# Second layer of eight experts with the stationary and the moving operand exchanged, in a vision-transformer kernel on one core

## The chip, the core and the metric

The kernel runs on one core of a Trainium2 chip. Its engines are TensorE (PE, matrix products into the eight PSUM banks), VectorE (DVE), ScalarE (ACT), GpSimd (POOL) and SyncE (SP, which here only starts DMAs). Each engine has its own stream of instructions; they wait for each other by semaphores. The metric is the time of the whole program on the device in microseconds (us), lower is better.

## What is computed

One block of a vision transformer with a mixture of experts. Four sequences of 1024 tokens and a class token, each token 64 numbers. After an embedding and an attention layer (both untouched here) comes the part that the change is in, cut from the reference:

```python
gate_logits = xf @ Wg + bg                      # 8 experts
top_w, top_i = jax.lax.top_k(gate_logits, 2)
top_w = jax.nn.softmax(top_w, axis=-1)
w_dense = jnp.sum(jax.nn.one_hot(top_i, E) * top_w[..., None], axis=1)
for e in range(E):                              # D = 64, H = 256, E = 8
    h = jax.nn.gelu(xf @ W1[e] + b1[e], approximate=False)
    out = out + w_dense[:, e:e + 1] * (h @ W2[e] + b2[e])
```

Every expert is computed for every token, and the weight (zero for six of the eight) is applied afterwards. The result is added to the tokens.

## The kernel before

The program is written out by hand for each engine; the order in the code is the order on the engine. A first part (embedding, projections, attention; `attend(b)` of the four sequences b) is followed by the experts' part, `experts(b)` for b = 0 to 3. Each sequence is worked in eight steps u = 0 to 7, and a step has two of the 16 tiles of 128 hidden units:

- `hidden(b, u + 1)` (L1843) is the first layer of the next step: eight fp16 matmuls of 512 columns, four with `WA` and four with `WB` (the low half of the split weights; these use half the rows each and lie side by side in pairs). They fill PSUM banks 0 to 3 with two tiles of 128 units x 1024 tokens.
- ScalarE's `gelu` (L725, the instruction at L733) takes each tile to SBUF in fp32, into one of the eight places `hid(x)`.
- `beside_experts` or `beside_first` (L1934, L1908) puts one smaller piece of work between: the transposed norm or the gate of the next sequence, its transposed weights, the class token's share, and the two below.
- `outputs(b, u - 1)` (L1865) is the second layer. The stationary operand is W2 (`w2_sb`, 128 hidden units x 64 features, fp32), the moving operand is gelu's result (128 x 512 tokens, fp32). Four such matmuls a step: two tiles of hidden units, each for two halves of the tokens. `tile_at` orders the tiles so that the two of a step belong to two different experts, and these two write the upper and the lower 64 partitions of one bank (rows `64 * o`), side by side. A pair of experts p is complete after two steps: features by partition, tokens by column, in banks 4 and 5.

The weights lie by token, so for outputs with tokens in columns they must be spread over partitions: `spread_weights` (L1887) makes them with two matmuls against a 0/1 matrix `sel_sb` for each pair, ScalarE's `copy_spread` (L711) takes the two banks (6, 7) to SBUF, and VectorE's `term(b, p)` (L1199, the instruction at L1213) multiplies banks 4 and 5 by them, two instructions of 512 columns for each pair. GpSimd's `add_term` (L1415) adds the terms up in `esum` (1024 columns). At the end of a sequence `split_sum` (VectorE, L1168) splits the sum into two fp16 halves, `fold_sum` (TensorE, L1902) brings it back to tokens by partition with 32 matmuls of 64 columns (two with the halves of the sum, two with b2, for each of eight token tiles), and `add_tokens` (VectorE, L1175) adds it to `h_tok`. This happens in step 2 of the next sequence; for the last one it is written out at the end, where the last pair is folded in fp32 (L2022: stationary 128 x 128 fp32 of `eterm`, moving the 128 x 64 fp32 matrix `fold`).

Waits that matter: `outputs` waits until `term` has read the bank that it starts to overwrite (`term_ready`); `hidden` waits until gelu has read its banks; `gelu` waits until the place in the ring of eight is free.

Of the kernel before, what the change touches and what calls it, by code (L numbers as in the profile page):

```python
# [19 lines left out]
F16 = mybir.dt.float16  # L20
# [9 lines left out]
D = 64  # L30
SEQ = V * NP
# [12 lines left out]
XB = NBLK * 4 * V  # L44
OG = 128 // NF
# [4 lines left out]
def build(nc, x, cls_tok, wf, wqk, wv, beta, wg, bg, w1, b1, w2, b2,  # L50
          dft, ident, qtab, ktab, negmask, before, sel, out):
    ctx = ExitStack()
    with ctx:
# [19 lines left out]
        wspread = later(4 * SEQ, 2 * SEQ).rearrange("p (r n) -> p r n", r=2)  # L73

        last_split = wspread[:, 0, :].bitcast(F16).rearrange("p (g n) -> p g n", g=2)
# [7 lines left out]
        esum = later(own + 2 * AD + 2 * AE, SEQ)  # L83
        eterm = later(own + 2 * AD + 2 * AE + SEQ, SEQ)
        esplit = eterm.bitcast(F16).rearrange("p (g n) -> p g n", g=2)
# [8 lines left out]
        fold = sb("fold", [128, D])  # L94
        fold16 = sb("fold16", [128, D], F16)
# [54 lines left out]
        sel_sb = sb("sel_sb", [128, E // 2, 128], F16)  # L150
# [144 lines left out]
        first_done = sem("first_done")  # L295
        pair_done = sem("pair_done")
        spread_done = sem("spread_done")
        spread_copied = sem("spread_copied")
        term_ready = sem("term_ready")
        sum_ready = sem("sum_ready")  # L300
        sum_hi = sem("sum_hi")
        sum_lo = sem("sum_lo")
        last_first = sem("last_first")
        last_added = sem("last_added")
        last_hi = sem("last_hi")
        last_lo = sem("last_lo")
        fold_done = sem("fold_done")
# [26 lines left out]

        PAIRS = E // 2
# [47 lines left out]

        def outputs_of(x):

            return x // 2 - HID_RING // 2

        def tile_at(x):

            return 2 * (2 * (x // 4) + x % 2) + x % 4 // 2
# [79 lines left out]
        def _(sp):  # L471
# [26 lines left out]
            for g in range(2):  # L498
                sp.dma_start(sel_sb[64 * g:64 * g + 64, :, :], sel[0:64].rearrange("p (a m) -> p a m", m=128)).then_inc(ffn_w_landed, 16)
            for g in range(2):  # L500
                sp.dma_start(wgf[64 * g:64 * g + 64, :], wg).then_inc(gate_w_landed, 16)
# [13 lines left out]
            with sp.Fori(0, B - 1) as b:  # L515

                sp.wait_ge(tokens_done, b + 1)
                sp.dma_start(out[bass.ds(b, 1), 1:SEQ + 1, :].rearrange("a (i p) d -> p (a i) d", p=128),
                             h_tok[:, bass.ds(b * TILES, TILES), :]).then_inc(stored, 16)
            for k in range(2):  # L520
                sp.wait_ge(tokens_done, B + k)
                sp.dma_start(out[B - 1, 1 + 512 * k:513 + 512 * k, :].rearrange("(i p) d -> p i d", p=128),
                             h_tok[:, (B - 1) * TILES + 4 * k:(B - 1) * TILES + 4 * k + 4, :]).then_inc(stored, 16)
# [3 lines left out]
        def _(act):  # L527
# [93 lines left out]
            def split_weights():  # L621
                act.wait_ge(ffn_w_landed, 96)
# [88 lines left out]
            def copy_spread(b, p):  # L711
                act.wait_ge(spread_done, b * PAIRS + p + 1)
                if not (b == 0 and p < 2):

                    act.wait_ge(term_ready, 2 * (b * PAIRS + p - 1))
                nc.scalar.activation(wspread[:, p % 2, :], banks(6, 2), ACT.Copy).then_inc(spread_copied, 1)  # L716

# [7 lines left out]
            def gelu(b, x):  # L725

                n = tile_at(x % HT)
                act.wait_ge(hid_done, b * HT + x + 1)
                if not (b == 0 and x < HID_RING):

                    before = outputs_of(x)
                    act.wait_ge(pair_done if before % 2 else first_done, b * PAIRS + before // 2 + 1)
# [3 lines left out]
            def beside(b, u):  # L736

                if b == 0:
# [4 lines left out]
                    if u in (2, 4, 6, 7):  # L743
                        copy_spread(0, min(u // 2 - 1, 2) if u < 7 else 3)
# [17 lines left out]
                if u % 2 == 1:  # L762
                    copy_spread(b, u // 2)
# [15 lines left out]
        def _(dve):  # L779
# [10 lines left out]
            nc.vector.tensor_tensor(fold[:, :], ic[:, 0:D], ic[:, D:2 * D], ALU.add).then_inc(ident16_set, 1)  # L790
            nc.vector.tensor_tensor(fold16[:, :], ic[:, 0:D], ic[:, D:2 * D], ALU.add).then_inc(ident16_set, 1)
# [286 lines left out]
            def gate_weights(q):  # L1078
# [10 lines left out]
                nc.vector.tensor_copy(wcur[:, s, 0, 0:E], weights[:, s, :]).then_inc(w_ready, 1)  # L1089
                dve.wait_ge(w_ready, 2 * q + 1)  # L1090
                nc.vector.tensor_tensor(wcur[:, s, 1, 0:E], weights[:, s, :], wcur[:, s, 0, 0:E], ALU.subtract).then_inc(w_ready, 1)
# [76 lines left out]
            def split_sum(b):  # L1168

                dve.wait_ge(sum_ready, (b + 1) * (PAIRS - 1))  # L1170
                nc.vector.tensor_copy(esplit[:, 0, :], esum).then_inc(sum_hi, 1)
                dve.wait_ge(sum_hi, b + 1)
                nc.vector.tensor_tensor(esplit[:, 1, :], esum, esplit[:, 0, :], ALU.subtract).then_inc(sum_lo, 1)

            def add_tokens(b):  # L1175

                tokens = h_tok[:, b * TILES:(b + 1) * TILES, :]
                dve.wait_ge(fold_done, b + 1)
                nc.vector.tensor_tensor(tokens, ps[:, 6, :].rearrange("p (t d) -> p t d", d=D), tokens, ALU.add).then_inc(tokens_done, 1)
# [19 lines left out]
            def term(b, p):  # L1199

                dve.wait_ge(spread_copied, b * PAIRS + p + 1)
                dve.wait_ge(pair_done, b * PAIRS + p + 1)
# [888 lines left out]
```

## Time and profile before

| | us |
|---|---|
| median of 3 runs | 286.49 (286.02 to 288.01) |
| the profiled execution's own time | 286.21 |
| its span (first to last instruction) | 284.4 |
| TensorE busy | 257.3 (90% of the span) |
| VectorE busy | 188.2 (66%) |
| ScalarE busy | 184.6 (65%) |
| GpSimd busy | 121.3 (43%) |

### The profile page before, as it was taken

Reading aid. Unit: us, or ns where it says so; the run is one execution under the profiler, and the core shown is the slowest. Engines: PE = TensorE matmul, PEld = TensorE weight load, DVE = VectorE, ACT = ScalarE, POOL = GpSimd, SP = SyncE. Lnnn points to the kernel's source line nnn. Section 1 sums busy time; section 2 is a strip of 40 time slices with the busy share of each in tenths; the row PEclk is TensorE's granted clock in tenths of the full one; section 3 lists DMA queues with packets and bytes.
Section 4 is the critical chain, followed back from the end, with each engine's and each line's share of the span. In section 5 each row is a group of like instructions: output and inputs, shape, how many; then the busy total and the mean of one; then the engine's idle time right before and its main releaser. Section 6 shows DMA issues by size and latency. Waiting matters only on the chain.

```text
span 284.4 us, 6171 instructions
## 1 busy us (share of the span) xinstructions
PE 257.3 (90%) x2525; PEld 121.6 (43%) x2525; DVE 188.2 (66%) x366; ACT 184.6 (65%) x218; POOL 121.3 (43%) x90
## 2 busy tenths in 40 slices
PE   0788799999999998998989999899999999999995
PEld 0753343336555564664756333234223323224244
DVE  3156287667888877679789668867772566193156
ACT  0223444649869769679986786866677577774730
POOL 1011812497895883994902223530632123340300
PEclk9999999999999999999999999999999999999999
DMA  6999993504000400000000000001000010001001
GB/s 159 272 325 348 286 193 61 116 2 112 2 3 0 113 2 2 2 1 2 2 2 2 2 1 0 0 2 38 0 2 0 2 37 0 2 1 39 0 2 37
DMA packets 19271, 15.48 MB, mean 54 GB/s; under 512 B 8076, under 2 KB 17678, under 8 KB 19244
## 3 DMA queue, kind: packets, MB, share of 16 engines
q1 hardware_dynamic: 14596, 10.64, 16.2%
q10 hardware_dynamic: 4648, 4.46, 5.7%
q8 instruction: 20, 0.33, 0.5%
q14 instruction: 7, 0.06, 0.1%
HBM read 11.68 MB, written 1.05 MB: 45 GB/s over the span
## 4 chain that ended last, share of the span: by engine, by line
PE 58%; DVE 18%; ACT 9%; DMA 5%; issue 5%; SPq 2%; POOL 1%; DVEq 0%; ACTq 0%; POOLq 0%
PE ps L1878 13%; PE ps L1646 7%; PE ps L1858 7%; DMA xs<-x_dram 5%; PE ps L1448 4%; PE ps L1665 4%; PE ps L1860 4%; PE ps L1617 3%; DVE xs L1213 3%; ACT xs L664 2%; ACT xs L677 2%; PE ps L1672 2%; DVE mpart L990 2%; PE ps L1566 2%; DVE chosen L1067 1%
## 5 line engine op out<-in xcount | busy, mean ns | idle before, releaser
L1388 POOL TENSOR_TENSOR xs<-xs 128x1024 f16<-128x1024 f32 x24 | 51.2, 2150 | 17.1 <-ACT xs L677 15.6
L733 ACT ACTIVATE xs<-ps,b_sb 128x1024 f32<-128x1024 f32 x32 | 33.9, 1110 | 15.3 <-PE ps L1861 15.3
L1418 POOL TENSOR_TENSOR xs<-xs 128x1024 f32<-128x1024 f32 x10 | 23.7, 2370 | 42.8 <-DVE xs L1213 42.8
L1213 DVE TENSOR_TENSOR xs<-ps,xs 128x512 f32<-128x512 f32 x30 | 19.3, 685 | 29.2 <-PE ps L1878 20.4
L664 ACT ACTIVATE xs<-ps 128x1024 f16<-128x1024 f32 x32 | 33.3, 1041 | 6.4 <-PE ps L1646 6.0
L990 DVE TENSOR_REDUCE mpart<-ps 128x1 f32<-128x512 f32 x48 | 31.4, 689 | 6.4 <-PE ps L1617 6.4
L1858 PE MATMUL ps<-FA,WA 128*128 128x512 f16 x128 | 33.3, 381 | 1.7 <-ACT xs L677 1.3
L677 ACT ACTIVATE xs<-ps 128x1024 f32<-128x1024 f32 x32 | 33.4, 1043 | 1.9 <-POOL xs L1388 1.9
L1448 PE MATMUL ps<-xs,G 128*64 128x512 f32 (+1 forms) x160 | 31.4, 518 | 2.4 <-DMA xs<-x_dram 2.4
L1878 PE MATMUL ps<-xs,w_sb 128*64 128x512 f32 x128 | 30.8, 603 | 0.6 <-DVE xs L1213 0.6
L733 ACT ACTIVATE QA<-ps,b_sb 128x1024 f32<-128x1024 f32 x16 | 16.9, 1109 | 11.3 <-PE ps L1861 11.3
L1395 POOL TENSOR_TENSOR csum<-euler,csum 128x8 f32<-128x8 f32 (+1 forms) x5 | 7.6, 1530 | 38.0 <-DVE csum L1076 38.0
L1858 PEld LDWEIGHTS ps<-FA,WA 128*128 128x128 f16 x128 | 9.9, 97 | 29.4 <-issue 20.3
L1646 PE MATMUL ps<-QA,KA 128*128 128x512 f16 x64 | 19.1, 381 | 2.5 <-ACT xs L677 1.8
L733 ACT ACTIVATE QB<-ps,b_sb 128x1024 f32<-128x1024 f32 x16 | 16.9, 1110 | 5.8 <-PE ps L1861 5.8
L1617 PE MATMUL ps<-KA,QA 128*128 128x512 f16 x48 | 17.7, 382 | 2.1 <-DVE ckeyT L984 1.1
L1665 PE MATMUL ps<-Vh,xs 128*128 128x65 f16 x256 | 19.4, 194 | 0.0
L1665 PE MATMUL ps<-Vl,xs 128*128 128x65 f16 x256 | 19.4, 194 | 0.0
L1860 PE MATMUL ps<-FA,WB 64*128 64x512 f16 x64 | 19.3, 382 | 0.0
L1861 PE MATMUL ps<-parts,WB 64*128 64x512 f16 x64 | 19.3, 382 | 0.0
L1646 PE MATMUL ps<-QB,KB 128*128 128x512 f16 x64 | 19.0, 379 | 0.0
L716 ACT ACTIVATE xs<-ps 128x1024 f32<-128x1024 f32 x16 | 16.4, 1023 | 2.3 <-PE ps L1891 2.3
(240 smaller groups left out, 522.8 us busy)
## 6 DMA issues: line engine op xcount, KB each, us to landing
xs<-x_dram ACTq DMA_DIRECT2D x3, 1024.0 KB, 17.8
xs<-x_dram SPq DMA_DIRECT2D x3, 1024.0 KB, 19.0
w1f<-w_dram SPq DMA_DIRECT2D x2, 512.0 KB, 15.4
QB<-xs SPq DMA_DIRECT2D x6, 128.0 KB, 2.4
KB<-xs SPq DMA_DIRECT2D x6, 128.0 KB, 2.3
out_dram<-h_tok SPq DMA_DIRECT2D x3, 256.0 KB
wf_sb<-wf_dram SPq DMA_DIRECT2D x1, 630.0 KB
xs<-x_dram SPq DMA_DIRECT2D x1, 576.0 KB, 9.4
```

The source lines that it names most:

```text
L664: nc.scalar.activation(Phi[:, t % PART_RING, :], banks(2 * (t % 2), 2), ACT.Exp).then_inc(phi_done, 1)
L677: nc.scalar.activation(P32[:, t % P_RING, :], banks(2 * (t % 2), 2), ACT.Exp).then_inc(exp_done, 1)
L733: nc.scalar.activation(hid(x), banks(2 * (x % 2), 2), ACT.Gelu, bias=b1_sb[:, n:n + 1], scale=1.0 / WSCALE).then_inc(gelu_done, 1)
L990: nc.vector.tensor_reduce(mpart[:, i, k:k + 1], ps[:, 6 + k, :], AX_X, ALU.max).then_inc(side_free[k], 1)
L1213: nc.vector.tensor_tensor((eterm if p else esum)[:, part], ps[:, 4 + k, :], wspread[:, p % 2, part], ALU.mult).then_inc(term_ready, 1)
L1388: nc.gpsimd.tensor_tensor(Plo[:, t % PART_RING, :], P32[:, t % P_RING, :], Phi[:, t % PART_RING, :], ALU.subtract).then_inc(plo_done, 1)
L1448: last = nc.tensor.matmul(ps[64 * h:64 * h + 64, b % 2, n], G[:, q, a, :], blocks_of(b)[:, first + a:first + a + count, q, 32 * h:32 * h + ...
L1646: last = nc.tensor.matmul(ps[:, pair + k, :], KX[:, cols(b, 128 * t, 128)], QX[:, cols(b, 512 * k, 512)], start=(g == 0), stop=(g == 1))
L1665: last = nc.tensor.matmul(sum_tile(i), Phi[:, t % PART_RING, 128 * i:128 * i + 128], VX[:, bass.ds(b * TILES + t, 1), :], start=(t == 0 an ...
L1858: nc.tensor.matmul(ps[:, 2 * o + k, :], WA[:, at[o]:at[o] + 128], FA[:, cols(bb, 512 * k, 512)], start=True, stop=False)
L1860: nc.tensor.matmul(ps[:, 2 * o, :], WB[0:64, at[o]:at[o] + 128], FA[0:64, cols(bb, 0, 512)], start=False, stop=True)
L1878: last = nc.tensor.matmul(ps[64 * o:64 * o + 64, 4 + k, :], w2_sb[:, tile_at(x), :], hid(x)[:, 512 * k:512 * k + 512], start=(u % 2 == 0), ...
```

## The change

- `outputs(b, e)` now does one expert a step. The stationary operand is gelu's result (128 hidden units x 128 tokens, fp32), the moving operand is W2 (128 x 64, fp32). Two matmuls (the expert's two tiles of hidden units) for each of eight token tiles, 16 a step, into one bank (4 or 5, in turn) with tokens by partition. `tile_at` is gone: tiles are taken in order.
- `spread_weights`, `copy_spread`, `split_sum`, `fold_sum` and the matrices for them are gone. `weigh` (VectorE) multiplies one bank by the expert's weights, broadcast over 64 features, into a ring of two terms; `add_term` (GpSimd) adds each term of 512 columns to the tokens.
- b2's share comes from `bias_sum` (TensorE: eight fp16 matmuls of 64 columns in bank 6, for each sequence), added to the tokens by VectorE's `add_bias`. For one matmul instead of two, the weights' high and low parts stand twice in `wcur`, and SP moves the low half of b2 beside its high half with four small DMAs.
- At the end, the last expert's halves are weighed and added by VectorE and stored one after the other.
- `gate_power` and the `add_term`s keep one queue on GpSimd, with 31 additions of 512 columns where there were 10 of 1024.

```diff
-            def outputs(b, u):
-                pe.wait_ge(gelu_done, b * HT + 2 * u + 2)
...
-                for k in range(2):
-                    if u % 2 == 0 and not b == u == 0:
-                        pe.wait_ge(term_ready, 2 * (b * PAIRS + u // 2 - 1) + k + 1)
-                    for o in range(2):
-                        x = 2 * u + o
-                        last = nc.tensor.matmul(ps[64 * o:64 * o + 64, 4 + k, :], w2_sb[:, tile_at(x), :], hid(x)[:, 512 * k:512 * k + 512],
-                                                start=(u % 2 == 0), stop=(u % 2 == 1))
+            def outputs(b, e):
+                k = b * E + e
+                last_expert = k == B * E - 1
+                pe.wait_ge(gelu_done, b * HT + 2 * e + 2)
...
+                elif k >= 2:
+                    pe.wait_ge(term_ready, k - 1)
+                for i in range(TILES):
+                    bank = 4 + e % 2
+                    if last_expert and i >= TILES // 2:
+                        if i == TILES // 2:
+                            pe.wait_ge(term_ready, k)
+                        bank = 4
                     for o in range(2):
+                        n = 2 * e + o
+                        last = nc.tensor.matmul(ps[:, bank, D * i:D * i + D], hid(n)[:, 128 * i:128 * i + 128], w2_sb[:, n, :],
+                                                start=(o == 0), stop=(o == 1))
+                    if last_expert and i == TILES // 2 - 1:
+                        last.then_inc(last_half, 1)
+                last.then_inc(expert_done, 1)
+
+            def bias_sum(b):
+                if b == 0:
+                    pe.wait_ge(b2_moved, 64)
+                pe.wait_ge(wT_copied, b + 1)
                 for i in range(TILES):
-                    last = fold_parts(b, i, ps[:, 6, D * i:D * i + D], esplit, True, True)
-                last.then_inc(fold_done, 1)
+                    last = nc.tensor.matmul(ps[:, 6, D * i:D * i + D], weights_of_tile(b, i), B2A[:, i // 4, :], start=True, stop=True)
+                last.then_inc(bias_done, 1)
```

```diff
+            def add_bias(b):
+                dve.wait_ge(bias_done, b + 1)
+                dve.wait_ge(term_added, b * E + 1)
+                tokens = tokens_of_tiles(b, 0, TILES)
+                nc.vector.tensor_tensor(tokens, ps[:, 6, :].rearrange("p (t d) -> p t d", d=D), tokens, ALU.add).then_inc(bias_added, 1)
...
+            def term(b, e):
+                k = b * E + e
+                dve.wait_ge(expert_done, k + 1)
+                if k >= TERM_RING:
+                    dve.wait_ge(term_added, k - TERM_RING + 1)
+                weigh(b, e, 0, TILES, ps[:, 4 + e % 2, :])
+
+            def weigh(b, e, first, count, outputs):
+                w = weights[:, b * TILES + first:b * TILES + first + count, e].unsqueeze(2).broadcast_to([128, count, D])
+                nc.vector.tensor_tensor(eterm[:, e % TERM_RING, first:first + count, :], outputs.rearrange("p (t d) -> p t d", d=D), w,
+                                        ALU.mult).then_inc(term_ready, 1)
...
+            def add_term(b, e):
+                k = b * E + e
+                pool.wait_ge(term_ready, k + 1)
+                if e == 1:
+                    pool.wait_ge(bias_added, b + 1)
+                elif e:
+                    pool.wait_ge(term_added, k)
+                tokens = h_tok[:, b * TILES:(b + 1) * TILES, :]
+                nc.gpsimd.tensor_tensor(tokens, tokens, eterm[:, e % TERM_RING, :, :], ALU.add).then_inc(term_added, 1)
```

On TensorE, step 1 of the last sequence before the change. `FA`, `parts` are the normed tokens, `WA`, `WB` W1's halves, `xs` and `QA` places of gelu's results, `w_sb` is W2; a row gives the line, the operation, the output and the inputs, the output's partitions x columns of one matmul, and how many stand in a row:

```order
L1858 MATMUL ps<-FA,WA 128x512 x4
L1860 MATMUL ps<-FA,WB 128x512
L1861 MATMUL ps<-parts,WB 128x512
L1860 MATMUL ps<-FA,WB 128x512
L1861 MATMUL ps<-parts,WB 128x512
L1891 MATMUL ps<-w1f,sel_sb 128x512 x2
L1878 MATMUL ps<-QA,w_sb 64x512 x4
```

The same step after the change:

```order
L1810 MATMUL ps<-FA,WA 128x512 x4
L1812 MATMUL ps<-FA,WB 128x512
L1813 MATMUL ps<-parts,WB 128x512
L1812 MATMUL ps<-FA,WB 128x512
L1813 MATMUL ps<-parts,WB 128x512
L1837 MATMUL ps<-w_sb,QA 128x64 x16
```

The spread of the weights is gone, and four matmuls with 64 stationary and 512 moving columns have become 16 with 128 stationary and 64 moving columns.

On VectorE, the end of the program before the change (from the last full `term` on):

```order
L1213 TENSOR_TENSOR xs<-ps,xs 128x512 x2
L1274 TENSOR_TENSOR xs<-xs 128x1024
L1276 CAST xs<-xs 128x1024
L1278 TENSOR_TENSOR xs<-xs 128x1024
L1289 TENSOR_TENSOR xs<-ps,xs 128x512 x2
L1195 TENSOR_REDUCE scls<-ocls 4x64
L1197 TENSOR_TENSOR h_tok<-h_tok,scls 4x64
L1294 TENSOR_TENSOR h_tok<-ps,h_tok 128x256 x2
```

And after it:

```order
L1173 TENSOR_TENSOR xs<-ps,weights 128x512 x2
L1158 TENSOR_REDUCE scls<-ocls 4x64
L1160 TENSOR_TENSOR h_tok<-h_tok,scls 4x64
L1173 TENSOR_TENSOR xs<-ps,weights 128x256
L1237 TENSOR_TENSOR h_tok<-h_tok,xs 128x256
L1173 TENSOR_TENSOR xs<-ps,weights 128x256
L1237 TENSOR_TENSOR h_tok<-h_tok,xs 128x256
```

The addition and the split of the last sum are gone, and behind the last matmul stand a product and an addition of half a bank where there was an addition alone.

## Rows read from the trace of the kernel before

**Rows 1.** The page: busy time by engine, and TensorE's granted clock in 40 slices.

```profile
PE 257.3 (90%) x2525; PEld 121.6 (43%) x2525; DVE 188.2 (66%) x366; ACT 184.6 (65%) x218; POOL 121.3 (43%) x90
...
PEclk9999999999999999999999999999999999999999
```

**Rows 2.** Busy time by stretch (length, then each engine, then clock): the experts' second layer.

```profile
157.40:278.40 121.00, 117.66 (x792) 39.19 (x790) 73.32 (x133) 84.54 (x88) 35.27 (x20) 1.00 0.03 8
```

**Rows 3.** TensorE's waits from 157.4 us on: total, times, longest.

```profile
PE ps L1779 <- DVE xs L1091: 1.4, 2, 1.2
PE ps L1891 <- DVE logits L1064: 0.8, 2, 0.4
PE ps L1878 <- DVE xs L1213: 0.6, 1, 0.6
```

**Rows 4.** Timeline of TensorE, two steps: start, length of the group, line.

```profile
199.64 1.04 PE L1858 MATMUL ps<-FA,WA 128*128 128x512 f16 x4
...
200.61 0.39 PE L1860 MATMUL ps<-FA,WB 64*128 64x512 f16 x1
...
201.15 1.94 PE L1878 MATMUL ps<-xs,w_sb 128*64 128x512 f32 x8
...
203.02 1.04 PE L1858 MATMUL ps<-FA,WA 128*128 128x512 f16 x4
...
204.43 0.38 PE L1891 MATMUL ps<-w1f,sel_sb 64*128 64x512 f16 x2
...
204.74 1.94 PE L1878 MATMUL ps<-QA,w_sb 128*64 128x512 f32 x8
```

**Rows 5.** Timeline of matmuls and weight loads (PEld) in fp32 with few moving columns.

```profile
279.49 1.86 PEld L2022 LDWEIGHTS ps<-fold,xs 128*128 128x128 f32 x16
...
269.92 1.95 PE L1827 MATMUL ps<-w_sb,hcls 128*4 128x64 f32 x32
...
23.69 0.97 PEld L1477 LDWEIGHTS ps<-ic,parts 128*128 128x128 f32 x8 [0.81 <-issue]
...
49.44 1.16 PE L1477 MATMUL ps<-ic,parts 128*128 128x130 f32 x8
50.44 0.19 PE L1524 MATMUL ps<-WPh,xT 128*128 128x64 f16 x1
```

**Rows 6.** Durations of one weight load and one matmul at L2022 (minimum, median, maximum in ns).

```profile
L2022 PEld LDWEIGHTS ps<-fold,xs x16: 191/192/193, 279.5 to 281.2; 128*128 128x128 f32 x16
L2022 PE MATMUL ps<-fold,xs x16: 275/276/303, 279.5 to 281.2; 128*128 128x64 f32 x16
```

**Rows 7.** Timeline of TensorE: first row and end of a fold of 32 fp16 matmuls.

```profile
194.15 0.22 PE L1897 MATMUL ps<-fold,xs 128*128 128x64 f16 x2
...
195.08 0.17 PE L1772 MATMUL ps<-GA,FA 128*128 128x8 f16 x1
```

**Rows 8.** Timeline of TensorE: the first and the last of the second layer's matmuls.

```profile
157.43 1.94 PE L1878 MATMUL ps<-QA,w_sb 128*64 128x512 f32 x8
...
274.68 3.65 PE L1878 MATMUL ps<-xs,w_sb 128*64 128x512 f32 x16 [0.62 <-DVE xs L1213]
```

**Rows 9.** Timeline of VectorE: its last instruction, 256 columns.

```profile
281.54 0.42 DVE L1294 TENSOR_TENSOR h_tok<-ps,h_tok 128x256 f32<-128x256 f32 x1 [0.39 <-PE ps L2022]
```

**Rows 10.** The other engines in a step: gelu, a term, an addition (mean ns after busy us).

```profile
201.04 2.12 ACT L733 ACTIVATE QB<-ps,b_sb 128x1024 f32<-128x1024 f32 x2 [1.14 <-PE ps L1861]
...
L1213 DVE TENSOR_TENSOR xs<-ps,xs 128x512 f32<-128x512 f32 x30 | 19.3, 685 | 29.2 <-PE ps L1878 20.4
...
L1418 POOL TENSOR_TENSOR xs<-xs 128x1024 f32<-128x1024 f32 x10 | 23.7, 2370 | 42.8 <-DVE xs L1213 42.8
```

**Rows 11.** Timeline around a gate's ranks on VectorE, and the addition beside it.

```profile
172.88 2.36 POOL L1418 TENSOR_TENSOR xs<-xs 128x1024 f32<-128x1024 f32 x1 [4.91 <-DVE xs L1213]
...
172.73 0.23 DVE L1064 SCALAR_TENSOR_TENSOR logits<-ps,bg_sb 128x64 f32<-128x64 f32 x1
...
173.25 2.07 DVE L1067 TENSOR_TENSOR chosen<-logits,top 128x64 f32<-128x64 f32 x1
...
178.51 0.22 DVE L1076 TENSOR_REDUCE csum<-expd 128x8 f32<-128x64 f32 x1
```

More of the change, by code:

```diff
@@ L44 @@
 XB = NBLK * 4 * V
+TERM_RING = 2
 OG = 128 // NF
@@ L1290, in _ @@
+                    if u == 6 and b == B - 1:
+                        class_token()
+                    if u:
+                        term(b, u - 1)
+                    elif b:
+                        term(b - 1, E - 1)
+                    beside(b, u)
             class_token_sum()
             for k in range(2):
[L1292 to L1295 removed]
+                if k == 0:
+                    dve.wait_ge(last_half, 1)
+                    dve.wait_ge(term_added, B * E - TERM_RING)
+                else:
+                    dve.wait_ge(expert_done, B * E)
@@ L1428, in _ @@
                     rstd(N2 + 3, 128, TILES + 1)
-                for p in range(1, PAIRS - 1 if b < B - 1 else PAIRS - 2):
-                    add_term(b, p)
+                add_terms(b, 3, E)
+            gate_power(B)
+            add_terms(B - 1, 0, E - 1)
         @block.tensor
@@ L1821, in class_outputs @@
                 pe.wait_ge(hcls_gelu, 1)
-                pe.wait_ge(b2_lo, 1)
-                for g, W in enumerate((B2A, B2B)):
-                    nc.tensor.matmul(ps[0:B, 6, 0:D], weights_of(B), W[0:64, 0, :], start=(g == 0), stop=(g == 1))
+                nc.tensor.matmul(ps[0:B, 6, 0:D], weights_of(B), B2A[0:64, 0, :], start=True, stop=True)
                 for e in range(E):
@@ L1887, in spread_weights @@
-            def spread_weights(b, p):
-                for k in range(2):
-                    rows = slice(64 * k, 64 * k + 64)
-                    last = nc.tensor.matmul(ps[:, 6 + k, :], sel_sb[rows, p, :], weights_of(b)[rows, :], start=True, stop=True)
-                last.then_inc(spread_done, 1)
-            def fold_parts(b, i, to, parts16, start, stop):
-                for g in range(2):
-                    nc.tensor.matmul(to, parts16[:, g, 128 * i:128 * i + 128], fold16[:, :], start=(start and g == 0), stop=False, skip_group_check=not stop)
-                for g, W in enumerate((B2A, B2B)):
-                    last = nc.tensor.matmul(to, weights_of_tile(b, i), W[:, i // 4, :], start=False, stop=(stop and g == 1), skip_group_check=not stop)
-                return last
@@ L2014, in _ @@
             outputs(B - 1, HT // 2 - 1)
-            pe.wait_ge(spread_copied, B * PAIRS)
-            pe.wait_ge(last_lo, 1)
-            for i in range(TILES):
-                fold_parts(B - 1, i, ps[:, 6 + i // 4, D * i:D * i + D], last_split, i % 4 == 0, False)
-            for k in range(2):
-                pe.wait_ge(term_ready, 2 * B * PAIRS - 1 + k)
-                for i in range(4 * k, 4 * k + 4):
-                    last = nc.tensor.matmul(ps[:, 6 + k, D * i:D * i + D], eterm[:, 128 * i:128 * i + 128], fold[:, :], start=False, stop=(i % 4 == 3), skip_group_check=True)
-                last.then_inc(fold_done, 1)
 def _tables():
```

240 lines of the change are left out of this document (68 added, 172 removed).

## The prediction

> **What bounds the kernel now.** I read the busy time by engine first: TensorE is busy in 90% of the span, no other engine in more than 66%, and the granted clock is 0.9 or more in all 40 slices, so it is at the level of 2.4 GHz throughout [rows 1]. Then the stretch that the change is in, from the first matmul of the second layer at 157.4 us to the end of the last [rows 2]: in 121.0 us TensorE is idle for 3.3, while ScalarE works 84.5, VectorE 73.3 and GpSimd 35.3. The list of TensorE's waits names the idle time: 1.4 us for the gate's weights, 0.8 for the gate's logits to be read, 0.6 for a term [rows 3]. So this part is TensorE's work laid end to end, and what the change does to the time is what it does to TensorE's work, unless another engine falls behind the new pace.
>
> How a step is made up [rows 4]: the first layer takes 201.15 - 199.64 = 1.51 us, the second 203.02 - 201.15 = 1.87, the spread of the weights, every second step, 204.74 - 204.43 = 0.31.
>
> **The second layer, the largest term.** Before, a step has four matmuls, eight records, for 1.87 us. After, it has 16 matmuls of 128 stationary and 64 moving columns in fp32. The trace has this very shape: eight such matmuls fold the last pair at the end. Their 16 weight loads span 1.86 us, and one lasts 0.192 [rows 5, 6], so from one start to the next it is (1.86 - 0.19) / 15 = 0.111 us a record and 0.223 a matmul. Is that the load or the matmul? Two neighbours tell. With 4 stationary and the same 64 moving columns, 32 records take 1.95 us, at most 0.061 each; with 128 stationary and 130 moving columns the pace is again (0.97 - 0.19) / 7 = 0.111 [rows 5]. Doubling the moving columns costs nothing and taking the stationary ones away halves the price: 0.111 is the load of 128 fp32 columns, and 64 moving columns can't cover it. Sixteen matmuls make 32 x 0.1113 = 3.56 us. To this comes the turn to the next fp16 matmul: where it follows a row of eight such records it starts 50.44 - 49.44 = 1.00 us after their start, not 8 x 0.111 = 0.89 [rows 5], so 0.11 more. The bounds are 3.56 (turn hidden) and 3.67; I take 3.67, since that row has the same two kinds of matmul in succession, and since the 1.87 of before contains its own turn. The step grows by 3.67 - 1.87 = 1.80 us, and 32 of them by **57.6 us**. The arithmetic done is the same: before, two column groups worked side by side with long runs of 512 columns, which amortise each load; after, each load serves 64 columns.
>
> The Trainium skill has a rule on each side. "TensorE: Matmul & The Clock Gate", section "Step-by-step: what each phase is for", says that the next tile's weights are loaded while the present matmul runs. By itself that would hide the loads and give the 274 us of rival (1) in place of 331; the pace of 0.111 us above speaks against it for loads this long, and the Trainium skill's section "Weight-path perf modes" on the same page adds that the fast load is off for fp32. In the Trainium skill, "TensorEngine Tiling (Array Packing)", section "When to Use Tiling", advises swapping the operands and tiling by columns where the moving side has only 64: that is the form which this change leaves, and the rows above say the same.
>
> **What goes on TensorE.** The spreads: 16 x 0.31 = -5.0 us. Three folds in the steps: one takes 195.08 - 194.15 = 0.93 us for 32 fp16 matmuls [rows 7], so -2.8. The fourth stands behind the last matmul of the second layer, and is counted with the end. Coming in: `bias_sum` four times, eight fp16 matmuls at 0.93 / 32 = 0.029 and a turn of 0.1, 0.33 each, +1.3. The class token's bias has one matmul less, nothing. Together **-6.5 us**.
>
> **The waits.** TensorE will be later by 1.8 us in each step, and what it waited for comes at VectorE's, ScalarE's and GpSimd's pace. ScalarE: two gelus in 2.12 us [rows 10] and one smaller copy in a step of 1.51 + 3.67 = 5.2. VectorE: one product of a bank instead of two on every second step, the same 32 in all at 0.69 us [rows 10]; I price the new form (weights broadcast from SBUF) at the same, since it reads the same bank. GpSimd: 31 additions of 512 columns, by half of the 2.37 us for 1024 [rows 10] about 1.2 each, one in 5.2 us. No engine comes near. The waits of rows 3 have a step of slack more, or their reason is gone (bank 6 with its spread weights), so I take off all of the idle time: **-3.3 us**. If all of it came back, it would be 3.3 us on top; this is the upper bound.
>
> The chain that could fall behind is the gate's: `gate_ranks` took from 172.73 to 178.73 us, with one instruction of 0.23 drawn out to 2.07 beside an addition of GpSimd [rows 11]. On VectorE it stands between two terms. `outputs(b, e)` waits for the term of e - 2, which is two steps, 10.4 us, before; ranks, one term and the late start of the term behind make 6.0 + 0.7 + 1 = 7.7. That holds. SP's new DMAs of b2 are four small ones that are queued behind the attention's moves and needed only at step 2; SP starts nothing else between. The first part of the program, up to 157 us, loses two constants on VectorE and two small DMAs, and I price it at nothing: what hides there is TensorE's and the input's own work; half a microsecond either way.
>
> **The end.** Before, from the last matmul of the second layer (274.68 + 3.65 = 278.33 [rows 8]) to the span's end it is 6.1 us: split, fold, product, fp32 fold, addition, store. After, it is a product of 256 columns and an addition, each 0.42 by the last instruction of before [rows 9], 0.1 for the semaphores, and the store, 284.40 - 281.96 = 2.44: **3.4 us**. The class token's sum and the first half lie beside the last four token tiles' matmuls, which take 1.8 us.
>
> **The sum.** The stretch from 157.43 to 278.33 is 120.9 us. 120.9 + 57.6 - 6.5 - 3.3 = 168.7, so the last matmul ends at 326.1; with the end 329.5 us of span. The profiled execution took 286.21 us with a span of 284.4, 1.8 outside it: 331.3. Its own time lies 0.3 below the median of the runs, so I forecast **331 us**, 15% slower than before. With the turn hidden, 31 x 0.11 less, 328; with all waits back, 335.
>
> **Rivals.** (1) The loads hide, and 64 moving columns set the pace. Then 32 records at 0.061 are 1.95 us, the same as the 1.94 of now, so the step stays, the 6.5 and 3.3 us are gained and the end is shorter by 2.7: 286.5 - 12.5 = 274, faster. (The Trainium skill's pull-ahead of loads, named above, is this mechanism.) It decides if a load of 128 fp32 columns takes less than the matmul before it. Against it stand both fp32 rows at 0.111, whatever the moving columns; for it only that those rows are short. 2 in 100. (2) The gate's chain reaches TensorE: VectorE's ranks and products fall more than a step behind in each of three rounds, because each of 31 additions holds VectorE's short instructions up (the 2.07 us in rows 11). The price is one to two microseconds a round, 335 us; it decides once ranks, weights and two terms take more than 10.4 us. 13 in 100. (3) Load and matmul don't overlap at all when both operands come fresh from SBUF in this order: 0.111 + 0.061 a record, 5.5 us a step, 116 us instead of 57.6: 390. Against it is that the same happens in the eight matmuls of before at 0.111. 2 in 100. (4) The turn costs nothing, 328 us: 18 in 100. The forecast itself, 330 to 333, has 64, and 1 is left for a mixture in which the loads are half hidden.
>
> **Range and chances.** (4) and the forecast and the larger part of (2) are to be in it, with half a microsecond or so for the first part: 327 to 337. A change within 1% is about what the measurement can't tell from none. Faster by over 1% is rival (1), 0.02; slower by over 1% all the others, 0.97; within 1% would take that mixture, 0.01.
>
> **What would show it.** In the profile after, the new line of `outputs` should have 1024 records of matmuls, a start every 0.111 us and a group of 32 in 3.6 to 3.7; the step from one first layer to the next should be 5.2 us with TensorE's share at 93% or more of the span, its weight loads busy nearly all through the stretch, and ScalarE and VectorE idle for nearly half of each step, waiting for TensorE. If the records stand 0.06 apart, rival (1) holds; if TensorE shows idle time ended by VectorE at the gate's transposed weights or at `outputs`, rival (2). The prediction is wrong if the price of a record isn't that of the eight at the end, for instance because pairs that accumulate in one place or banks that are being read by VectorE make it another.

## The result and the profile after

| | before | after |
|---|---|---|
| median of 4 runs | 286.25 us (286.01 to 288.01) | 330.55 us (329.45 to 333.00) |
| ratio of the runs | | 1.156, 95% interval 1.152 to 1.160 |
| profiled execution, its span | 286.21, 284.4 us | 333.00, 331.0 us |

The change makes the kernel 44.3 us slower; 331 us was forecast, in a range of 327 to 337. Later the changed kernel ran four times more, with a median of 331.58 us (ratio 1.161, 1.156 to 1.167).

The page of the changed kernel, against [rows 1]: busy time by engine, and the granted clock in 40 slices.

```profile
PE 306.1 (92%) x3148; PEld 215.5 (65%) x3148; DVE 180.6 (55%) x357; ACT 170.3 (51%) x202; POOL 136.2 (41%) x111
...
PEclk9999999999799999999999999999999999999998
```

TensorE's weight loads (PEld) are busy for 215.5 us where it was 121.6; VectorE and ScalarE have less to do than before, GpSimd more. The clock has one dip in the first part, which is taken up below.

The stretch of the second layer, against [rows 2] (length, busy time of PE, PEld, DVE, ACT, POOL, clock, DMA):

```profile
160.50:327.80 167.30, 167.24 (x1463) 134.99 (x1461) 66.35 (x130) 69.97 (x72) 50.96 (x41) 1.00 0.03 6
```

In 167.3 us TensorE is idle for 0.06, and the list of its waits, whose longest are in [rows 3], is empty here. One step on TensorE, against [rows 4] (start, length, line):

```profile
203.72 3.79 PE L1837 MATMUL ps<-w_sb,QA 128*128 128x64 f32 x32
207.34 1.03 PE L1810 MATMUL ps<-FA,WA 128*128 128x512 f16 x4
...
208.84 3.79 PE L1837 MATMUL ps<-w_sb,QB 128*128 128x64 f32 x32
```

From the second layer's start to the next first layer it is 207.34 - 203.72 = 3.62 us where it was 1.87, and from one second layer to the next 5.12. The new matmuls last what those at L2022 lasted [rows 6]: median 275 ns, and 192 for a load.

```profile
L1837 PEld LDWEIGHTS ps<-w_sb,QA x256: 186/192/192, 160.5 to 313.1; 128*128 128x128 f32 x128
L1837 PE MATMUL ps<-w_sb,QA x256: 275/275/323, 160.5 to 313.2; 128*128 128x64 f32 x128
```

VectorE and GpSimd have the new work in the size that was assumed, and wait for most of the step (busy us, mean ns, idle time before them and what ended it; against [rows 10]):

```profile
L1366 POOL TENSOR_TENSOR h_tok<-h_tok,xs 128x512 f32<-128x512 f32 x31 | 40.0, 1289 | 100.6 <-DVE xs L1173 100.6
L1173 DVE TENSOR_TENSOR xs<-ps,weights 128x512 f32<-128x512 f32 (+1 forms) x33 | 22.2, 673 | 79.4 <-PE ps L1837 79.0
```

The end, against [rows 8, 9]: the last group of the second layer, then VectorE's product and addition of the last half.

```profile
320.43 7.31 PE L1837 MATMUL ps<-w_sb,xs 128*128 128x64 f32 x64
...
327.77 0.42 DVE L1173 TENSOR_TENSOR xs<-ps,weights 128x256 f32<-128x256 f32 x1 [0.59 <-PE ps L1837]
328.23 0.43 DVE L1237 TENSOR_TENSOR h_tok<-h_tok,xs 128x256 f32<-128x256 f32 x1
```

The last matmul ends at 327.74, and 3.3 us later the span does. Before it was 6.1.

Where the 46.8 us between the two profiled executions (333.00 - 286.21) are:

| part | before | after | difference | forecast |
|---|---|---|---|---|
| up to the first matmul of the second layer | 157.43 | 160.52 | +3.1 | 0 |
| from there to the end of the last | 120.9 | 167.2 | +46.3 | +47.8 |
| to the end of the span | 6.1 | 3.3 | -2.8 | -2.7 |
| outside the span | 1.8 | 2.0 | +0.2 | 0 |

The difference of 3.1 us in the first part is not what separates the two kernels; the experiments below show where it comes from.

### The profile page after: what moved, and what is told of

Its sections match the earlier page's. It is cut to its first block, busy times and chain, and to the rows that moved or that the text cites. A ratio compares the mean times of both kernels' runs of the same rounds, so it can differ in the third digit from the quotient of the medians.

```text
span 331.0 us, 7431 instructions
## 1 busy us (share of the span) xinstructions
PE 306.1 (92%) x3148; PEld 215.5 (65%) x3148; DVE 180.6 (55%) x357; ACT 170.3 (51%) x202; POOL 136.2 (41%) x111
## 4 chain that ended last, share of the span: by engine, by line
PE 77%; ACT 7%; DVE 6%; DMA 5%; issue 3%; SPq 2%; POOL 1%; DVEq 0%; ACTq 0%; POOLq 0%
PE ps L1837 36%; PE ps L1810 8%; PE ps L1600 6%; PE ps L1812 5%; DMA xs<-x_dram 5%; PE ps L1619 4%; PE ps L1402 4%; PE ps L1571 3%; ACT xs L642 2%; ACT xs L655 2%; PE ps L1626 1%; DVE mpart L954 1%; PE ps L1520 1%; PE ps L1764 1%; PE ps L1431 1%
## 5 line engine op out<-in xcount | busy, mean ns | idle before, releaser
L1366 POOL TENSOR_TENSOR h_tok<-h_tok,xs 128x512 f32<-128x512 f32 x31 | 40.0, 1289 | 100.6 <-DVE xs L1173 100.6
L1173 DVE TENSOR_TENSOR xs<-ps,weights 128x512 f32<-128x512 f32 (+1 forms) x33 | 22.2, 673 | 79.4 <-PE ps L1837 79.0
L1837 PEld LDWEIGHTS ps<-w_sb,xs 128*128 128x128 f32 x512 | 58.3, 192 | 3.6 <-issue 3.4
L1837 PE MATMUL ps<-w_sb,xs 128*128 128x64 f32 x512 | 60.1, 276 | 0.0
L655 ACT ACTIVATE xs<-ps 128x1024 f32<-128x1024 f32 x32 | 33.3, 1040 | 1.9 <-POOL xs L1330 1.9
L1837 PEld LDWEIGHTS ps<-w_sb,QA 128*128 128x128 f32 x256 | 29.2, 192 | 3.0 <-issue 3.0
L1837 PEld LDWEIGHTS ps<-w_sb,QB 128*128 128x128 f32 x256 | 29.2, 192 | 2.0 <-issue 1.7
L1837 PE MATMUL ps<-w_sb,QA 128*128 128x64 f32 x256 | 30.3, 276 | 0.0
L1837 PE MATMUL ps<-w_sb,QB 128*128 128x64 f32 x256 | 30.3, 276 | 0.0
L1571 PE MATMUL ps<-KA,QA 128*128 128x512 f16 x48 | 18.1, 391 | 3.5 <-DVE mpart L941 2.2
L1402 PEld LDWEIGHTS ps<-xs,G 128*64 128x64 f32 x160 | 10.5, 136 | 14.3 <-issue 10.6
```

The lines of the kernel that those rows point to most:

```text
L655: nc.scalar.activation(P32[:, t % P_RING, :], banks(2 * (t % 2), 2), ACT.Exp).then_inc(exp_done, 1)
L1366: nc.gpsimd.tensor_tensor(tokens, tokens, eterm[:, e % TERM_RING, :, :], ALU.add).then_inc(term_added, 1)
L1402: last = nc.tensor.matmul(ps[64 * h:64 * h + 64, b % 2, n], G[:, q, a, :], blocks_of(b)[:, first + a:first + a + count, q, 32 * h:32 * h + ...
L1571: nc.tensor.matmul(ps[:, 6 + k, :], QA[:, b * SEQ + 128 * i:b * SEQ + 128 * i + 128], KA[:, b * SEQ + 512 * k:b * SEQ + 512 * k + 512], st ...
L1837: last = nc.tensor.matmul(ps[:, bank, D * i:D * i + D], hid(n)[:, 128 * i:128 * i + 128], w2_sb[:, n, :], start=(o == 0), stop=(o == 1))
```

## Experiments

### Twice the moving columns

```diff
-    last = nc.tensor.matmul(ps[:, bank, D * i:D * i + D], hid(n)[:, 128 * i:128 * i + 128], w2_sb[:, n, :],
-                            start=(o == 0), stop=(o == 1))
+    last = nc.tensor.matmul(ps[:, bank, 128 * (i % 4):128 * (i % 4) + 128], hid(n)[:, 128 * i:128 * i + 128],
+                            w2_sb[:, 2 * e:2 * e + 2, :].rearrange("p n d -> p (n d)"), start=(o == 0), stop=(o == 1))
```

> The changed kernel with 128 moving columns in each matmul of the second layer instead of 64 (both W2 tiles of the expert side by side; it computes something else in the second layer, the number of matmuls and of weight loads stays 512 and 1024 records). My theory, that the load of 128 fp32 stationary columns sets the pace at 0.111 us a record and covers the moving columns: the time stays at 330 us, a group of 32 records stays at 3.6 us. Rival, the moving columns set or add to the pace (0.053 us more for each of 1024 records): 385 us. Rival, each load and its matmul run one after the other: also about 385.

Two token tiles now write the same place of the bank, so the result is another; the stationary operands are the same. Measured: 331.20 us, one run (span 329.1). The step on TensorE (start, length, line):

```profile
200.64 3.84 PE L1837 MATMUL ps<-w_sb,QA 128*128 128x128 f32 x32
204.32 1.03 PE L1810 MATMUL ps<-FA,WA 128*128 128x512 f16 x4
```

The group takes 204.32 - 200.64 = 3.68 us for twice the columns, 0.06 more than with 64. So the moving columns are covered by the load, up to 128 of them, and both rivals (385 us) are out.

### Half of the stationary columns

```diff
-    last = nc.tensor.matmul(ps[:, bank, D * i:D * i + D], hid(n)[:, 128 * i:128 * i + 128], w2_sb[:, n, :],
+    last = nc.tensor.matmul(ps[0:64, bank, D * i:D * i + D], hid(n)[:, 128 * i:128 * i + 64], w2_sb[:, n, :],
```

> The changed kernel with only 64 stationary columns in each matmul of the second layer (half of the tokens' outputs are left out, the number of matmuls stays). Theory of the load: a record falls from 0.111 to about 0.06 us, a group of 32 records from 3.6 to about 1.9, the whole to 276 to 282 us, if no other engine takes over. Rival, a fixed price for each fp32 record (issue, or the write to PSUM): 330 us, as before.

Measured: 285.46 us, one run. The step, and what TensorE waited for in the second part (total, times, longest):

```profile
202.62 2.08 PE L1837 MATMUL ps<-w_sb,xs 128*64 128x64 f32 x32
204.63 1.04 PE L1810 MATMUL ps<-FA,WA 128*128 128x512 f16 x4
```

```profile
PE ps L1733 <- DVE xs L1057: 4.0, 3, 1.7
PE ps L1716 <- DVE h_tok L1142: 2.0, 1, 2.0
```

The loads of this line (minimum, median, maximum in ns):

```profile
L1837 PEld LDWEIGHTS ps<-w_sb,QA x256: 132/138/138, 157.2 to 269.6; 128*64 128x64 f32 x128
```

The group takes 2.01 us, 0.063 a record, with the same number of instructions: no fixed price of a record stands behind the 0.111. The price goes with the stationary columns. The load's own record lasts 138 ns instead of 192, 54 less where the pace fell by 48, which fits the load; but the matmul's record became shorter by as much (222 ns for 275), so the records alone don't part the load from other work that goes with the stationary columns. With 64 stationary and 64 moving columns a record costs about what the moving columns alone cost in [rows 5] (0.061). The time came out 3.5 us above the range that I gave for it, since TensorE now waits 6.0 us for VectorE: 4.0 for the gate's weights and 2.0 for `add_bias`, which has to read bank 6 before the next transposed norm is written there. The first is rival (2) of the prediction, present in a step of 3.5 us and absent in one of 5.1; steps between were not tried.

### Half of the matmuls

```diff
-    for o in range(2):
-        n = 2 * e + o
-        last = nc.tensor.matmul(..., w2_sb[:, n, :], start=(o == 0), stop=(o == 1))
+    n = 2 * e
+    last = nc.tensor.matmul(..., w2_sb[:, n, :], start=True, stop=True)
```

> The changed kernel with every second matmul of the second layer left out (only the first of an expert's two tiles of hidden units). Theory, TensorE's work laid end to end is the time: 32 x 1.78 = 57 us less, 273 us, with a step of 3.35 us that ScalarE's 2.1 to 3.1 us still fit under. Rival, VectorE's and GpSimd's chain (gate, terms, additions) is close behind: 280 us or more, with waits of TensorE for VectorE.

Measured: 286.81 us, one run. TensorE's waits in the second part:

```profile
PE ps L1733 <- DVE xs L1057: 5.6, 3, 2.2
PE ps L1716 <- DVE h_tok L1142: 2.3, 1, 2.3
```

A group of 16 records takes 1.84 us (201.27 to 203.11), half of 3.62 and a little, as the theory says, but the kernel is 14 us above the 273. Of these, 7.9 us are waits for VectorE, 3.1 are in the first part (below), and a part of the rest is likely the clock, granted at 0.7 in a slice of the second part and in the last one. The rival is right here: once a step is down to 3.3 us, VectorE's chain is what comes next.

### The first part as it was

```diff
+            nc.vector.tensor_tensor(fold[:, :], ic[:, 0:D], ic[:, D:2 * D], ALU.add).then_inc(ident16_set, 1)
+            nc.vector.tensor_tensor(fold16[:, :], ic[:, 0:D], ic[:, D:2 * D], ALU.add).then_inc(ident16_set, 1)
...
+                sp.dma_start(sel_sb[64 * g:64 * g + 64, :, :], sel[0:64].rearrange("p (a m) -> p a m", m=128)).then_inc(ffn_w_landed, 16)
```

> The changed kernel with the two constants on VectorE and the two loads of the 0/1 matrix put back (unused), so that the first 157 us are as they were before the change. In the profile of the changed kernel the first matmul of the second layer started 3.1 us later than before, with TensorE's clock granted at half for some us at 87 to 91. If that comes from the small shift which these instructions' absence makes: 327 to 328 us in every run, mean clock 0.999, and the first such matmul at 157.4. If it is a matter of the changed second part or of chance: 329.5 to 333 as the changed kernel, mean clocks 0.992 to 0.997.

Measured: 329.80 us median of 4 (329.56 to 330.24), mean clocks 0.997 to 0.999, the first matmul of the second layer at 157.64 in the profile. The start is that of the first forecast, the time that of the second. But 327 to 328 was too low for either cause: the profiled run of 333.0 less 3.1 is 329.9. The kernel as changed was run again beside the fp16 runs below:

> The changed kernel itself once more, for its spread: its four runs were 329.45 to 333.0 with mean clocks of 0.997 and 0.992, those with the first part as before 329.56 to 330.24 with 0.997 to 0.999. If the first part's small shift costs, runs of 331.5 and 333 come again; if it was chance, 329.5 to 330.5.

It gave 329.62, 331.50, 331.66 and 334.03 us, and in its profile (the run of 329.62) the first matmul stands at 157.19, without any part being put back. So the change doesn't always bring what happened in the first profile, and the kernel before, in fp16, shows it too (below). The traces show what it is. VectorE, and the matmul that waits for its copy, in the profile of the changed kernel that took 333.0 us:

```profile
84.33 2.68 DVE L891 TENSOR_TENSOR nt<-n,nt 128x512 f16<-128x512 f32 x1
86.94 0.16 DVE L941 COPY mpart<-ps 128x8 f32<-128x8 f32 x1
```

```profile
87.15 1.03 PE L1571 MATMUL ps<-KA,QA 128*128 128x512 f16 x2 [1.68 <-DVE mpart L941]
```

and in the run of 329.62 us of the same kernel:

```profile
83.89 0.68 DVE L891 TENSOR_TENSOR nt<-n,nt 128x512 f16<-128x512 f32 x1
85.07 0.17 DVE L941 COPY mpart<-ps 128x8 f32<-128x8 f32 x1 [0.50 <-PE ps L1500]
```

```profile
85.30 0.61 PE L1571 MATMUL ps<-KA,QA 128*128 128x512 f16 x2 [0.26 <-DVE mpart L941]
```

The same instruction, beside a row of four subtractions of GpSimd, 2.1 us each, takes 0.68 or 2.68 us. Where it is short the row takes 8.9 us, and where it is long 8.4: one of the two engines waits for the other. In all eleven profiles of this study VectorE's instruction starts 6.24 to 6.26 us after the row does, in the short case and in the long one, so what decides lies below what the profile resolves.

In the long case TensorE stands still for 1.68 us (1.15 of the 2 us from 86 to 88) where it was 0.26, and here its clock falls behind that, from the level of 2.4 to that of 1.2 GHz (length, busy time of PE, PEld, DVE, ACT, POOL, clock):

```profile
86.00:88.00 2.00, 0.85 (x3) 0.30 (x4) 1.30 (x3) 1.54 (x2) 0.47 (x1) 0.75 0.00 0
88.00:90.00 2.00, 2.00 (x11) 0.90 (x10) 2.00 (x3) 0.07 (x1) 0.00 (x0) 0.50 0.00 0
90.00:92.00 2.00, 2.00 (x34) 1.53 (x32) 0.47 (x3) 1.87 (x2) 0.06 (x1) 0.89 0.00 0
```

So the 3 us have two parts: from the held-up instruction to the matmul at L1571 it is 1.4 us more (87.15 - 84.33 against 85.30 - 83.89), and from there to the next transposes (91.62 and 88.20 us) 1.6 us more, at the lower clock.

Over all eleven profiles the long form stands in four (the first of the changed kernel, half the matmuls, the kernel before in fp16, and the last fp16 run), and in those four the second layer starts between 160.2 and 160.8 us; in the other seven between 156.7 and 157.7. Both forms of the second layer are in both groups. In the kernel before in fp16 the clock stays at 2.4 GHz after the stall and falls only later, to 0.50 from 150 to 152 us; its second layer starts at 160.2 all the same. So the 3 us are a matter of how two instructions meet. Whether the changed kernel meets the long case more often than the one before, whose runs lay between 285.65 and 288.04 us but for one of 292.24, the runs do not settle: a case can be told only where there is a profile. The four runs with the first part put back lie within 0.7 us of each other, but four are too few to say more.

### The same exchange in fp16

```diff
-                nc.scalar.activation(hid(x), banks(2 * (x % 2), 2), ACT.Gelu,
+                nc.scalar.activation(hid16(x), banks(2 * (x % 2), 2), ACT.Gelu,
...
+            nc.gpsimd.tensor_copy(w2h[:, :, :], w2_sb[:, :, :]).then_inc(w2_half, 1)
...
-    last = nc.tensor.matmul(ps[:, bank, D * i:D * i + D], hid(n)[:, 128 * i:128 * i + 128], w2_sb[:, n, :],
+    last = nc.tensor.matmul(ps[:, bank, D * i:D * i + D], hid16(n)[:, 128 * i:128 * i + 128], w2h[:, n, :],
```

`hid16(x)` is the first half of the bytes of `hid(x)`, as fp16. GpSimd casts W2 while it waits for the gate.

> The changed kernel with gelu's results and W2 in fp16 in the second layer (W2 cast once by GpSimd while it waits). Theory, the price of the change is the load of fp32 columns: an fp16 load of 128 columns stands at 0.03 us a matmul in the fold of before, so a group of 16 takes 0.5 to 0.6 us instead of 3.6, and the step is ScalarE's two gelus (2.2 us and its smaller copies) instead of TensorE's 5.1. With nothing else in the way 32 x 2.5 us, 245 us; the two runs with a shorter step showed TensorE waiting for VectorE's gate chain (6 and 8 us), so 255 to 270. Rival, the form itself (64 moving columns, 512 matmuls, many small writes) costs whatever the type: over 286.

Measured: 268.86 us median of 4 (268.63 to 272.20), in the forecast range. The step is 3.1 us and not 2.5: TensorE waits 16.3 us in all for gelu (7.6 + 5.0 + 3.7) and 8.3 for VectorE.

The kernel before, with the same edits in its own form, here its matmuls:

```diff
-    last = nc.tensor.matmul(ps[64 * o:64 * o + 64, 4 + k, :], w2_sb[:, tile_at(x), :], hid(x)[:, 512 * k:512 * k + 512],
+    last = nc.tensor.matmul(ps[64 * o:64 * o + 64, 4 + k, :], w2h[:, tile_at(x), :], hid16(x)[:, 512 * k:512 * k + 512],
```

> The kernel before the change with gelu's results and W2 in fp16 in the second layer (four matmuls of 512 columns a step, in two column groups). The second layer falls from 1.87 to about 0.6 to 1.0 us a step, but ScalarE then has two gelus and every second step a copy of the spread weights, 2.65 us a step: 265 to 275 us. If the order of the two forms turns round in fp16 (e5 below e6), the loss of the change is the fp32 load and not its form; if e6 is also the faster in fp16, the form costs as well.

Measured: 275.37 us median of 5 (274.81 to 277.87), 0.4 above the forecast range.

| second layer in | form before | form after | after - before |
|---|---|---|---|
| fp32 | 286.25 | 330.55 | +44.3 |
| fp16 | 275.37 | 268.86 | -6.5 |

Against the kernel before, the ratios are 0.962 (0.959 to 0.964) for the old form and 0.943 (0.937 to 0.950) for the new one. Two groups of the new form in fp16, one step apart, TensorE and ScalarE:

```profile
199.10 0.64 PE L1844 MATMUL ps<-w2h,xs 128*128 128x64 f16 x16
200.25 0.59 PE L1816 MATMUL ps<-FA,WA 128*128 128x512 f16 x2 [0.51 <-ACT QB L708]
...
202.13 2.12 ACT L708 ACTIVATE xs<-ps,b_sb 128x1024 f16<-128x1024 f32 x2 [1.03 <-PE ps L1819]
202.24 0.64 PE L1844 MATMUL ps<-w2h,QA 128*128 128x64 f16 x16
```

Sixteen matmuls with the same stationary and moving columns are over in 0.64 us, the last one's way through the array included, where they took 3.79. The old form's four matmuls in fp16:

```profile
198.67 0.62 PE L1885 MATMUL ps<-xs,w2h 128*64 128x512 f16 x4
...
199.23 1.33 PE L1864 MATMUL ps<-FA,WA 128*128 128x512 f16 x4
```

From the start of a group to what follows it is 0.56 us here, and 0.48 in the new form (258.35 to 258.83, where two groups follow each other). So in fp16 TensorE does either form in about the same time, and the sign of the exchange turns round. The rival, that the form costs whatever the type, is out.

What the new form gains then is for the most part at the end. Between the two profiles (277.87 and 268.63 us; the first has the long case of above) the first part differs by 2.6 us, the stretch of the second layer by 1.7 (105.0 and 103.3), and the time from its last matmul to the end of the span by 5.0 (10.7 and 5.8), where the split and the folds have gone. A part of these 5.0 us is the clock: in the old form TensorE waits 2.6 us for the split, the clock is granted at 0.50 from 268 to 274 us, and the last fold, still in fp32, takes 3.65 us where it took 1.98 in the kernel before. The spreads, their copies on ScalarE and the three folds inside the stretch have their place in the 1.7; the runs do not part them.

### The order of the first layer

```diff
     for o in range(2):
...
         for k in range(2):
             nc.tensor.matmul(ps[:, 2 * o + k, :], WA[...], FA[...], start=True, stop=False)
-    for o in range(2):
         nc.tensor.matmul(ps[:, 2 * o, :], WB[0:64, ...], FA[0:64, ...], start=False, stop=True)
         last = nc.tensor.matmul(ps[:, 2 * o + 1, :], WB[64:128, ...], FH[64:128, ...], start=False, stop=True)
```

> The changed kernel in fp16 as in the run before, and the first layer's matmuls in another order: both halves of W1 for one tile of hidden units, then for the other. In the profile of the fp16 run a step took 3.1 us although the two gelus take 2.2: gelu waits for the whole first layer of both tiles, and the next first layer for gelu. If that cycle bounds the fp16 step, gelu starts 0.7 us earlier and the step falls to 2.4 to 2.7 us: 253 to 261 us. Rival, VectorE's gate chain, which TensorE waited for 8 us in that run, takes the gain: 263 to 269.

Measured: 266.33 us median of 4 (265.59 to 266.99), ratio 0.929 (0.924 to 0.933); the fastest version of this study. TensorE no longer waits for gelu, but 253 to 261 didn't come: the rival (263 to 269) took most of the gain. Where nothing stands in the way a step is down to 2.2 us, but TensorE waits 16.6 us in all:

```profile
PE ps L1739 <- DVE xs L1062: 11.9, 4, 4.1
PE ps L1722 <- DVE h_tok L1147: 3.9, 1, 3.9
```

The first row is the gate's weights, the second `add_bias`. The mean clock is 0.954 to 0.960 in these runs, against 0.972 to 0.989 in the order of before. TensorE waits less in all (16.6 us, where it was 24.6), but four times for 3 to 4 us at a stretch, where the longest single waits were 3.3 and 2.0. In three stretches that begin with such waits or follow them, 190 to 196, 208 to 214 and 232 to 238 us, the granted clock is 0.76, 0.72 and 0.72. In fp32 the same order:

> The changed kernel in fp32 with the same new order of the first layer's matmuls. Theory, TensorE is bound by its own work in the fp32 form and never waits for gelu: nothing to gain; one more turn between the two kinds of first-layer matmuls in a step, 32 x 0.1 us: 330 to 335 us, no less than the changed kernel. If it is faster by more than 1%, a wait for gelu was hidden in the fp32 steps after all.

Measured: 335.45, 337.62, 338.36 and 341.94 us, all above the forecast range; the three that lie together have a median 6.0 us above that of the changed kernel's second set. The step went from 5.12 to 5.33 us (205.25 - 199.92), 0.21 longer and not 0.1, and 32 x 0.21 is 6.7; between the two profiles (335.45 and 329.62 us, both with the short case) the stretch of the second layer grew by 6.2, from 167.2 to 173.4. TensorE's list of waits is empty here too: no wait for gelu was hidden in the fp32 steps.

```profile
199.92 0.59 PE L1810 MATMUL ps<-FA,WA 128*128 128x512 f16 x2
...
201.63 3.78 PE L1836 MATMUL ps<-w_sb,QA 128*128 128x64 f32 x32
205.25 0.59 PE L1810 MATMUL ps<-FA,WA 128*128 128x512 f16 x2
```

## Why the prediction was right, by its own steps

- **What bounds the kernel.** Right. TensorE's work laid end to end was the time before, and is more so after: idle 3.3 us in 121 before, 0.06 in 167 after.
- **The second layer, +57.6 us.** Right in its mechanism, 1.6 us too large. A step grew by 3.62 - 1.87 = 1.75 us, 56.0 in all. The pace was taken from eight matmuls of the same shape [rows 5, 6] and is the same within what the rows resolve: 32 loads span 3.65 us, (3.65 - 0.19) / 31 = 0.112 a record. The turn to the fp16 matmuls was taken at 0.11, from a row with 130 moving columns; it is 3.62 - 3.56 = 0.06 with 64. With 128 moving columns in the first experiment it was 3.68 - 3.56 = 0.12, so the row that I used was right for its own case. The reason that the prediction gave (the load of 128 fp32 columns, not covered by 64 moving ones) is shown from both sides: more moving columns cost nothing, half the stationary ones take the price of the record to 0.063. In fp16, with the same 128 stationary and 64 moving columns, sixteen matmuls take 0.48 us, 0.03 each. That the work which goes with the stationary columns is their load and nothing else is the plain reading of this, not a thing that was measured apart.
- **What goes and comes on TensorE, -6.5 us.** The bias sums stand at 212.46 to 212.69 in the trace after, 0.23 us each where I had 0.33; it makes 0.4 us in all. The sum of the stretch comes out at 167.2 against 168.7. The second layer and the bias sums would make it 2.0 less and not 1.5; where the other 0.5 is, no row was found to show.
- **The waits, -3.3 us.** Right: all gone. The margin was at most 1.6 us a step, for at 3.5 us a step TensorE waited for VectorE again.
- **The first part, nothing, half a microsecond either way.** Too narrow. The first profile had 3.1 us there, by the instruction on VectorE that was held up and the clock after it. The range covered it only because it had been drawn wider for other reasons, the waits and the gate's chain.
- **The end, 3.4 us.** 3.3 us.
- **The time, 331 us.** The mechanism was right, but that the median of 330.55 lies so near is partly luck: two errors have opposite signs. The sum gave 331.3 for the profiled execution. The one with the hold-up in the first part took 333.0 (1.5 less than reckoned in the stretch, 3.1 more in the first part), the later one without it 329.62.
- **The signs.** 1024 records, a group in 3.62 us and a step of 5.12 came as described. TensorE's share is 92% in the first profile and 93% in the later one. The weight loads were to be busy nearly all through the stretch; they are for 135.0 of 167.3 us, 81%. ScalarE and VectorE are idle for 58 and 60% of it, more than the nearly half.
- **Rival (1), the loads hide, 274 us.** Out by the time itself, and by the first two experiments. The Trainium skill's rule ("TensorE: Matmul & The Clock Gate", section "Step-by-step: what each phase is for") that the next tile's weights load while the present matmul runs is not contradicted by them: 128 moving columns at the same pace show that load and matmul do overlap. It is the longer of the two that counts, and for fp32 with 64 moving columns that is the load. In fp16 the same 16 matmuls take 0.64 us.
- **Rival (2), the gate's chain.** It didn't come in the changed kernel, but in each version of it with a step below 3.6 us: 6.0 us of waits for VectorE in 3.5 us a step, 7.9 in 3.3, 8.3 in 3.1, and 16.6 in the fp16 version with steps of 2.2. The prediction reckoned the chain at 7.7 us against two steps, which puts the point at a step of 3.85; the runs agree, but have nothing between 3.5 and 5.1. A part of these waits (2.0, 2.3, 3.3 and 3.9 us) is for `add_bias`, which the prediction had not named.
- **Rival (3), load and matmul one after the other, 390 us.** Out: a group would have taken 5.5 us and not 3.62, and the first experiment would have cost 55 us.
- **Rival (4), the turn costs nothing, 328 us.** Half right. The turn is 0.06, about midway between the nothing of this rival and the 0.11 of the forecast. With 0.06 the sum gives 331.3 - 32 x 0.05 = 329.7, beside the 329.62 of the profiled run without the hold-up.
- **The Trainium skill's advice** in "TensorEngine Tiling (Array Packing)", section "When to Use Tiling" (swap the operands and tile by columns where the moving side has 64) gives the better form here in fp32, by 44 us, and the worse one in fp16, by 6.5, as whole kernels with all that hangs on the form; on TensorE alone the two forms are within 0.1 us a step in fp16.

## What to carry to other kernels

Before two operands of a matmul are exchanged, take from the trace what one load of the new stationary operand costs in its type, and set it against the matmul that it must hide behind; the longer one is the pace. In this kernel a 128-column load cost 0.111 us in fp32, and 128 moving columns passed behind it at the same pace as 64; at about 0.06 us for 64 moving columns ([rows 5] and the second experiment) one can estimate that from some 120 on the columns would set the pace. Sixteen fp16 pairs with 64 moving columns passed in 0.64 us. An operation that stands once at the end of a kernel can price one that is to stand 512 times in its middle, if the shape and the type are the same and the engine that pays for it is the one that bounds.

## What the runs showed of the hardware that I had not expected

- One VectorE instruction of 128 x 512 took 0.68 or 2.68 us in different executions of the same program, beside GpSimd's subtractions of 2.1 us. The 2 us became 3: TensorE stood still for 1.7 us and its clock was granted at 0.50 from 88 to 90 us (in one of the four such profiles it fell only later). The Trainium skill ("SBUF — State Buffer", section "SBUF: two separate sides") describes a pair of ports that VectorE, with two inputs in SBUF, and GpSimd hold in turn for a whole instruction; the difference of 2.0 us, one subtraction of 2.1, fits that. New to me was that it can decide 1% of a kernel's time from one execution to the next.
- The order of eight fp16 matmuls, with one more change from full to half rows in a step, cost 0.21 us a step, 6.2 us over the stretch. That it is the change between full and half rows that costs is likely from the rows and was not tried by itself.
- With 128 moving columns, the turn from a group of fp32 matmuls to fp16 ones costs 0.12 us, with 64 it costs 0.06.
